# Four small first lots, and TensorE's later lots in a loop of two fed from a fixed place, in a kernel of field products

## What was changed

The first lots become 1, 1, 3 and 3 fields (before: 1, 4 and 3). From the end of tile 0 on, TensorE's instructions are a loop with two lots in its body. In a loop the address of a transpose's source is fixed, so ScalarE first copies x of each lot (128 x 128) to one of two fixed places. Lots of two fields at the end of a tile are taken four wide, over padding of zeros. The semaphore `filled` counts fields and no longer pieces. GpSimd keeps the same fields.

```diff
-LOTS = [1, 4, 3] + [4] * 10 + [2] + ([4] * 12 + [2]) * 3
-HEAD_LOTS = 3
+LOTS = [1, 1, 3, 3] + [4] * 10 + [2] + ([4] * 12 + [2]) * 3
+HEAD_LOTS = 4
+LOTS_PER_TILE = 13
+LEAD = HEAD_LOTS - HEAD_FIELDS // GROUP
+UNROLLED = LOTS_PER_TILE - 1 + LEAD
...
-POOL_LOTS = [2, 5]
+POOL_LOTS = [3, 6]
...
             @block.scalar
+                def copy_lot(n):
+                    group = n - LEAD
+                    col = group * P - group // LOTS_PER_TILE * (LOTS_PER_TILE * P - ROW)
+                    if n >= UNROLLED + 3:
+                        act.wait_ge(transposed, n - 1)
+                    nc.scalar.copy(x_lot[:, (n % 2) * P:(n % 2 + 1) * P],
+                                   x_sb[:, col:col + P]).then_inc(x_lot_ready, 1)
...
+                    if n >= UNROLLED and n + 2 < len(lots):
+                        copy_lot(n + 2)
                     act.wait_ge(transposed, n + 1)
...
             @block.tensor
+                def transpose(n, parity, source):
+                    pe.wait_ge(xT_ready, n - 1)
+                    nc.tensor.transpose(xT_ps[:, parity * 512:parity * 512 + P], source,
+                                        ident[:, :]).then_inc(transposed, 1)
...
+                def transpose_looped(n, parity):
+                    pe.wait_ge(x_lot_ready, n - UNROLLED)
+                    transpose(n, parity, x_lot[:, parity * P:(parity + 1) * P])
+
+                def project(n, parity, filled_before):
                     pe.wait_ge(xT_ready, n + 1)
...
+                    if filled_before is not None:
+                        pe.wait_ge(filled, filled_before)
+                    nc.tensor.matmul(proj_ps[:, bass.ds((n % BANKS) * 512, P)], xT[:, parity * P:(parity + 1) * P],
+                                     w_sb[:, bass.ds(((n - LEAD) % LOTS_PER_TILE) * P, P)],
+                                     start=True, stop=True).then_inc(projected, 1)
...
-                for n in range(len(lots)):
-                    if n + 1 < len(lots):
-                        transpose(n + 1)
...
-                    project(n)
+                behind = GROUP * (BANKS + LEAD - 1) + len(pool_fields)
+                with pe.Fori(UNROLLED, len(lots) - 2, 2) as n:
+                    transpose_looped(n + 1, (UNROLLED + 1) % 2)
+                    project(n, UNROLLED % 2, n * GROUP - behind)
+                    transpose_looped(n + 2, UNROLLED % 2)
+                    project(n + 1, (UNROLLED + 1) % 2, n * GROUP - behind + GROUP)
```

More of the change, by code:

```diff
@@ L44, in field_products_kernel @@
     pieces = [(a, b) for a, b in zip(cuts, cuts[1:]) if a not in pool_fields]
-    pieces_until = [sum(e <= b for _, e in pieces) for b in range(FIELDS + 1)]
+    filled_until = [sum(f not in pool_fields for f in range(b)) for b in range(FIELDS + 1)]
     pool_until = [sum(f < b for f in pool_fields) for b in range(FIELDS + 1)]
@@ L67, in field_products_kernel @@
         ring = sb("ring", [P, RING * ROW])
-        x_sb = sb("x_sb", [P, TILES * ROW])
-        w_sb = sb("w_sb", [P, ROW])
+        x_sb = sb("x_sb", [P, TILES * ROW + 2 * E])
+        w_sb = sb("w_sb", [P, LOTS_PER_TILE * P])
         w_first = sb("w_first", [E, HEAD_FIELDS * E])
         ident = sb("ident", [P, P])
-        xT_first = sb("xT_first", [E, HEAD_FIELDS * P])
+        early = sb("early", [P, HEAD_FIELDS * P])
+        xT_first = early[0:E, :]
+        x_lot = early[:, 0:2 * P]
+        proj_sb = early[:, 2 * P:2 * P + len(pool_fields) * E]
         xT = sb("xT", [P, 2 * P])
-        proj_sb = sb("proj_sb", [P, len(pool_fields) * E])
         xT_ps = ps("xT_ps", [P, 2 * 512])
@@ L87, in field_products_kernel @@
         w_loaded = [sem(f"w_loaded{i}") for i in range(GROUP)]
+        x_pad_zero = sem("x_pad_zero")
+        x_lot_ready = sem("x_lot_ready")
         ident_zero = sem("ident_zero")
@@ L96, in field_products_kernel @@
         stored = [sem(f"stored{s}") for s in range(IN_FLIGHT)]
-        w_fields = w_sb[:, :].rearrange("e (f g) -> e f g", g=E)
+        w_fields = w_sb[:, 0:ROW].rearrange("e (f g) -> e f g", g=E)
         w_first_fields = w_first[:, :].rearrange("e (f g) -> e f g", g=E)
@@ L118, in _ @@
                         sp.wait_ge(stored[c % IN_FLIGHT], times_stored(c - IN_FLIGHT))
-                    if pieces_until[b] > pieces_until[a]:
-                        sp.wait_ge(filled, pieces_until[b])
+                    if filled_until[b] > filled_until[a]:
+                        sp.wait_ge(filled, filled_until[b])
                     if pool_until[b] > pool_until[a]:
@@ L131, in _ @@
             def _(pool):
-                nc.gpsimd.memset(w_sb[:, HEAD:ROW], 0.0).then_inc(w_zero, 1)
+                nc.gpsimd.memset(w_sb[:, HEAD:LOTS_PER_TILE * P], 0.0).then_inc(w_zero, 1)
                 nc.gpsimd.memset(ident[:, :], 0.0).then_inc(ident_zero, 1)
@@ L136, in _ @@
                                         base=0, pattern=[[-1, P]], channel_multiplier=1).then_inc(ident_ready, 1)
+                nc.gpsimd.memset(x_sb[:, TILES * ROW:TILES * ROW + 2 * E], 0.0).then_inc(x_pad_zero, 1)
                 pool.wait_ge(x_head_loaded, 16)
@@ L172, in _ @@
                         .to_broadcast([P, fields, F, E]),
-                        op=ALU.mult).then_inc(filled, 1)
+                        op=ALU.mult).then_inc(filled, fields)
             @block.scalar
@@ L177, in _ @@
                 act.dma_start(w_first_fields, w_rows[:, 0:HEAD_FIELDS, :]).then_inc(w_first_loaded, 16)
+                def copy_lot(n):
[5 more added lines that the diff above has]
+                                   x_sb[:, col:col + P]).then_inc(x_lot_ready, 1)
                 for n, (a, b) in enumerate(lots):
                     half = (n % 2) * 512
+                    if n == UNROLLED:
+                        for t in range(1, TILES):
+                            act.wait_ge(x_loaded[t], 16)
+                        act.wait_ge(x_pad_zero, 1)
+                        act.wait_ge(projected, HEAD_LOTS)
+                        copy_lot(n + 1)
+                    if n >= UNROLLED and n + 2 < len(lots):
+                        copy_lot(n + 2)
                     act.wait_ge(transposed, n + 1)
@@ L187, in _ @@
                             act.wait_ge(projected, n - 1)
-                        rows = (b - a) * E
-                        nc.scalar.copy(xT[0:rows, (n % 2) * P:(n % 2 + 1) * P],
-                                       xT_ps[0:rows, half:half + P]).then_inc(xT_ready, 1)
+                        nc.scalar.copy(xT[:, (n % 2) * P:(n % 2 + 1) * P], xT_ps[:, half:half + P]).then_inc(xT_ready, 1)
                     if n - 1 in POOL_LOTS:
@@ L195, in _ @@
                         bank = ((n - 1) % BANKS) * 512
-                        act.wait_ge(projected, n)
+                        act.wait_ge(projected, max(n, HEAD_LOTS))
                         nc.scalar.copy(proj_sb[:, k:k + (pb - pa) * E],
@@ L208, in _, with transpose_first @@
             def _(pe):
-                def transpose(n):
+                def transpose_first(n):
                     a, b = lots[n]
@@ L214, in transpose @@
                         pe.wait_ge(xT_ready, n - 1)
-                    if a <= F // 2 < b:
-                        pe.wait_ge(x_tile_loaded, 16)
[L217 to L230, removed]
-                    pe.wait_ge(xT_ready, n + 1)
[L232 to L249, removed]
@@ new lines, in transpose_first, with project_first @@
+                    for i in range(b - a):
+                        last = nc.tensor.transpose(xT_ps[0:E, half + i * P:half + (i + 1) * P],
+                                                   x_sb[:, (a + i) * E:(a + i + 1) * E], ident[:, :])
+                    last.then_inc(transposed, 1)
+                def project_first(n):
+                    a, b = lots[n]
+                    pe.wait_ge(xT_ready, n + 1)
+                    for i in range(b - a):
+                        last = nc.tensor.matmul(proj_ps[:, n * 512 + i * E:n * 512 + (i + 1) * E],
+                                                xT_first[:, (a + i) * P:(a + i + 1) * P],
+                                                w_first[:, (a + i) * E:(a + i + 1) * E], start=True, stop=True)
+                    last.then_inc(projected, 1)
@@ new lines, in transpose, with transpose_written_out @@
+                def transpose(n, parity, source):
+                    pe.wait_ge(xT_ready, n - 1)
+                    nc.tensor.transpose(xT_ps[:, parity * 512:parity * 512 + P], source,
+                                        ident[:, :]).then_inc(transposed, 1)
+                def transpose_written_out(n):
+                    if n == LEAD + (F // 2) // GROUP:
+                        pe.wait_ge(x_tile_loaded, 16)
+                    if n == UNROLLED:
+                        pe.wait_ge(x_loaded[1], 16)
+                    transpose(n, n % 2, x_sb[:, (n - LEAD) * P:(n - LEAD + 1) * P])
@@ L251, in _ @@
                 pe.wait_ge(ident_ready, 1)
                 pe.wait_ge(x_head_loaded, 16)
```

(28 more changed lines are left out.)

## What the kernel has to compute

```python
proj = jnp.einsum('bfe,feg->bfg', x, w)            # (512, 50, 32)
out = proj[:, :, None, :] * x[:, None, :, :]       # (512, 50, 50, 32)
y = out.reshape(512, 2500, 32)                     # 163.84 MB
```

## Where the time went without the edit

| | before |
|---|---|
| time, median of 3 runs (range) | 393.68 us (393.67 to 394.22) |
| the profiled execution: its time, its span | 393.61 us, 391.8 us |
| DMA: bytes, mean rate over the span | 167.36 MB, 427 GB/s |
| DMA rate from 100 to 350 us | 434 GB/s, busy share 1.00 |
| busy: VectorE, TensorE, GpSimd, ScalarE | 328.1, 53.7, 26.2, 17.1 us |
| VectorE's first product starts; second starts | 6.31 us; 8.80 us, after 0.67 us of waiting for TensorE (L240) |
| first store issued | 10.65 us |
| VectorE idle until a stored chunk frees its place | 22.7 us, 14 times |

### One profiled run, no edit

How to read it: one execution, slowest core, us unless ns; L and a number is a source line. 1 busy time by engine, 2 the same in 40 slices (tenths; PEclk the granted TensorE clock), 3 DMA queues, 4 the chain that set the end, 5 groups by cost and what they waited for, 6 DMA issues and landing times.

```text
span 391.8 us, 708 instructions
## 1 busy us (share of the span) xinstructions
PE 53.7 (14%) x174; PEld 35.2 (9%) x174; DVE 328.1 (84%) x67; ACT 17.1 (4%) x60; POOL 26.2 (7%) x14
## 2 busy tenths in 40 slices
PE   5512121221111200111012112021121000000000
PEld 4401010110100100110001001010010000000000
DVE  3999999999999998898989889898988989893000
ACT  2300000000000000000000000000000000000000
POOL 1896000000000000000000000000000000000000
DMA  8999999999989989899898999999999999999996
GB/s 311 410 429 429 450 418 450 470 406 441 470 376 466 460 388 465 388 465 459 388 465 389 465 453 394 465 459 394 459 394 459 459 394 459 394 459 459 394 465 273
DMA packets 6147, 167.36 MB, mean 427 GB/s; under 512 B 2176, under 2 KB 2176, under 8 KB 2816
## 3 DMA queue, kind: packets, MB, share of 16 engines
q1 hardware_dynamic: 5872, 167.29, 99.1%
q10 hardware_dynamic: 272, 0.03, 0.1%
HBM read 3.48 MB, written 163.84 MB: 427 GB/s over the span
## 4 chain that ended last, share of the span: by engine, by line
DMA 47%; DVE 29%; issue 11%; POOL 2%; PE 2%; ACT 0%; SPq 0%; DVEq 0%; POOLq 0%
DMA out_dram<-ring 46%; DVE ring L167 29%; POOL ring L141 2%; PE proj_ps L240 1%; DMA x_sb<-in_r_inputs_dram 1%; PE xT_ps L221 1%; PE xT_ps L224 0%; ACT proj_sb L197 0%; SPq L120 0%; DVEq L162 0%; POOLq L140 0%; SPq L122 0%
## 5 line engine op out<-in xcount | busy, mean ns | idle before, releaser
L167 DVE TENSOR_TENSOR ring<-x_sb,proj_ps 128x6400 f32<-128x6400 f32 (+3 forms) x66 | 327.4, 5023 | 28.0 <-DMA out_dram<-ring 22.7
L246 PE MATMUL proj_ps<-w_sb,xT 128*128 128x128 f32 (+1 forms) x100 | 37.3, 477 | 257.2 <-DVE ring L167 256.1
L246 PEld LDWEIGHTS proj_ps<-w_sb,xT 128*128 128x128 f32 (+1 forms) x100 | 25.2, 313 | 273.8 <-issue 271.1
L141 POOL TENSOR_TENSOR ring<-x_sb,proj_sb 128x1600 f32<-128x1600 f32 x7 | 24.8, 3577 | 8.9 <-ACT proj_sb L197 8.9
L189 ACT COPY xT<-xT_ps 128x128 f32<-128x128 f32 (+1 forms) x50 | 13.2, 265 | 277.2 <-PE xT_ps L224 277.2
L224 PE MATMUL xT_ps<-ident,x_sb 128*128 128x128 f32 (+1 forms) x50 | 21.3, 427 | 0.0
L224 PEld LDWEIGHTS xT_ps<-ident,x_sb 128*128 128x128 f32 (+1 forms) x50 | 11.1, 221 | 0.5
L240 PE MATMUL proj_ps<-w_first,xT_first 32*128 32x32 f32 x16 | 4.0, 400 | 0.0
L240 PEld LDWEIGHTS proj_ps<-w_first,xT_first 32*128 32x128 f32 x16 | 3.6, 320 | 1.0 <-issue 1.0
L221 PE MATMUL xT_ps<-ident,x_sb 128*32 128x128 f32 x8 | 2.0, 410 | 4.4 <-DMA x_sb<-in_r_inputs_dram 4.4
L150 DVE MEMSET w_sb<- 128x800 f32 x1 | 0.7, 725 | 1.0 <-PEq L276 1.0
(11 more groups left out here) (1 smaller groups left out, 0.1 us busy)
## 6 DMA issues: line engine op xcount, KB each, us to landing
out_dram<-ring SPq DMA_DIRECT2D x19, 7200.0 KB, 35.5
out_dram<-ring SPq DMA_DIRECT2D x1, 6400.0 KB, 22.3
out_dram<-ring SPq DMA_DIRECT2D x1, 5600.0 KB, 15.8
out_dram<-ring SPq DMA_DIRECT2D x3, 1600.0 KB, 5.6
out_dram<-ring SPq DMA_DIRECT2D x1, 4000.0 KB, 12.4
x_sb<-in_r_inputs_dram SPq DMA_DIRECT2D x3, 800.0 KB, 7.1
out_dram<-ring SPq DMA_DIRECT2D x1, 2400.0 KB, 7.1
x_sb<-in_r_inputs_dram SPq DMA_DIRECT2D x2, 400.0 KB, 3.8
```

The lines of the kernel that those rows point to most:

```text
L141: nc.gpsimd.tensor_tensor(out=ring[:, f * ROW:(f + 1) * ROW].rearrange("p (j e) -> p j e", e=E), in0=x_sb[:, 0:ROW].rearrange("p (j e) -> ...
L167: nc.vector.tensor_tensor(out=ring[:, slot * ROW:(slot + fields) * ROW].rearrange("p (i j e) -> p i j e", i=fields, e=E), in0=x_sb[:, x_co ...
L246: last = nc.tensor.matmul(proj_ps[:, bank:bank + rows], xT[0:rows, (n % 2) * P:(n % 2 + 1) * P], w_sb[0:rows, f * E:f * E + rows], start=T ...
```

## Timing with the edit

The edit hardly moved the run time (+0.13%).

With the change the kernel takes 394.32 us (median of 20 runs, 394.15 to 394.68) against 393.73 us (median of 20, 393.52 to 394.68) for the kernel before: a ratio of 1.0013, 95% interval 1.0007 to 1.0019. It is slower by about 0.6 us, where 0.7 us less was forecast.

The account below looks back on a forecast made before the run. Stores were taken to bound the kernel; 0.2 us lost to 0.3 us gained at the start and likeliest 0.6 us gained at the end summed to 0.7 us, giving 393.0 us, with 8 chances in 10 between 391.9 and 394.1 us.

Parts of the forecast that it names:

- about 0.1 us gained at the start: First stores up to 22 us: the sum of the start, given as 0.2 us lost to 0.3 us gained.
- 0.6 us gained at the end: Last stores: the end comes 0 to 1.5 us earlier, likeliest 0.6 us, if the loop removes fetches on a late engine.
- That the stores bound the kernel: 100 to 350 us: DMA engines busy throughout at 434 GB/s, VectorE waits; TensorE's loop and ScalarE's copies off the path.
- That an earlier first store gains little: Start: first store about 1.1 us earlier than 10.65 us, but loads keep DMA engines busy from 10 to 12 us.
- That TensorE does as much work before GpSimd's lot, so that this comes 0 to 0.3 us later: Third chunk, waiting for GpSimd's second product (ends 18.2 us): equal TensorE work before it, so 0 to 0.3 us later.
- That the idle part of 20 to 22 us, about 0.5 us, stays or grows: DMA engines from 20 to 22 us: idle share 0.26 x 2 = 0.5 us, which stays or grows.
- That the loop takes away an instruction fetch that holds up a late engine, and so 0.6 us at the end: Mid-run, queue 14's two fetches, if TensorE's and on a late engine, vanish: end 0 to 1.5 us earlier, likeliest 0.6.
- the shares from 389 to 391 us: DMA busy shares at the end, 0.19 and 0.09 of 16: one or two engines finish up to 1.5 us behind.
- The way to the other side that was named: Loop's jumps or ScalarE's longer program fetch more, GpSimd's chunk 0.3 us later: about 394.7 us; slower had chance 0.12.

Follow-up runs that it names:

- the first lots alone: Kernel before with first lots of 1, 1, 3 and 3; TensorE stays written out, no copies of x: 394.08 us against 393.66 us, ratio 1.0009.
- the loop alone: The change with first lots put back to 1, 4 and 3; loop, copies of x, padded lots stay: 394.19 us against 393.66 us, ratio 1.0010.
- ScalarE's copies alone: Kernel before with ScalarE copying x of each lot from the end of tile 0 to places nobody reads: 393.73 us against 393.67 us, ratio 1.0001.

## Looking back

### Why the prediction was wrong

The kernel became slower by 0.6 us (394.32 against 393.73 us), and the forecast was 0.7 us faster. With both parts of the change in place, the main cause of the loss is the first lots: with lots of 1, 1, 3 and 3 fields GpSimd gets its first projection 0.49 us later, the third store, which needs GpSimd's second product, goes out at 18.75 instead of 18.27 us, and the DMA engines, which bound the kernel, are idle for 0.76 us before its data. With the change kept but GpSimd's lot let through 0.5 us sooner, 0.49 us of the loss was gone. The loop adds the rest, on the one DMA engine that finishes last; tried alone it cost 0.53 us, and the first lots alone 0.42 us.

In the profiled executions the kernel took 0.75 us more. Of this, 0.44 us is how much later the median of the sixteen DMA engines finished its last chunk (the first lots), and 0.31 us is what comes behind that (the loop). The forecast had about 0.1 us gained at the start and 0.6 us gained at the end. So two steps failed: the start was off by some 0.5 us, and the end, the larger miss, by some 0.9 us.

- **That the stores bound the kernel: right.** From 21 to 388 us no DMA engine was idle in any of the runs. Nothing that TensorE, ScalarE or VectorE did in that time moved the median engine: it finished at 389.24 us before and at 389.22 us with the loop alone.
- **That an earlier first store gains little: right.** It went out 1.15 us earlier (9.50 us; about 1.1 us was forecast). That closed the 0.22 us in which the engines had been idle between 9 and 12 us, and the second store was done 0.36 us sooner; but this time was lost again in the wait for the third.
- **That TensorE does as much work before GpSimd's lot, so that this comes 0 to 0.3 us later: the first step that failed.** The number of transposes and products is the same, but not what covers the waits. Before, four transposes of the second lot ran while ScalarE copied the first one; with one transpose in that place TensorE waits 0.33 us for the copy (4.81 to 5.14 us). One lot more also costs 0.21 us more in products, and the transposes 0.08 us less; with the load 0.04 us later that is 0.5 us, as measured. It came 0.49 us later, and the median engine finished 0.44 us later (389.68 against 389.24 us). With the whole change but GpSimd's lot let through 0.5 us sooner, the kernel took 393.83 us; with a fill of 1.44 us put before GpSimd's first product in the kernel before, it took 1.39 us more. So this path costs the end one for one.
- **That the idle part of 20 to 22 us, about 0.5 us, stays or grows: misread.** A low share in a short stretch was taken for idle engines. By the packets the engines of the kernel before were busy there throughout, and the third store came just in time; so any delay of it went to the end in full, and any further gain from earlier stores was out of reach.
- **That the loop takes away an instruction fetch that holds up a late engine, and so 0.6 us at the end: right that there was such a fetch, though on another queue than the one named, and wrong as to the sum; the second step that failed.** The late engine of the kernel before (1.75 us behind the median) was indeed the one that a fetch of 16,384 bytes had held up, and it is gone with the loop. But a second engine was only 0.41 us ahead of it (1.34 us behind), so no more than that was to be had; the shares from 389 to 391 us, from which the forecast was made, don't tell the two apart. And this second engine loses some 2.4 ns with each instruction executed. The change executes 306 more of them, 229 on TensorE's sequencer (the loop's register and branch instructions above all), so this engine ends 1.93 us behind (2.14 us with the loop alone), later than the one that was relieved. Its last packet is also followed by 0.13 us more until the program ends. An idle loop of 401 instructions on GpSimd, with no data moved, did the same to the kernel before (2.30 us behind, 394.29 us); ScalarE's copies alone did not (393.73 us).
- **The way to the other side that was named** (the loop's jumps or ScalarE's longer program cause more fetches, and GpSimd's chunk 0.3 us later, 394.7 us) was right in its second half only. After 20 us the kernel with the change fetched twice, the one before three times.

The parts don't add up to the whole: the first lots alone cost 0.42 us, the loop alone 0.53 us, both together 0.59 us, with intervals of up to some 0.35 us on either side. A part of the difference is in the traces: where the engines had run dry before the third store, the lag of this second engine, which grows with each chunk, ended lower. It was 1.18 us with the first lots alone and 1.17 us with the fill before GpSimd's product, against 1.34 us in the kernel before, and 1.93 us with the change (with GpSimd's lot late or let through sooner), against 2.14 us with the loop alone. So a dry start went with some 0.2 us less of this lag; why wasn't tried.

The Trainium skill, "Runtime: NRT & Kernel Launch", section "Instruction fetch mechanics", says that an engine's instructions are refilled in blocks of 16 KiB through a queue of its own, at a cost that is mostly hidden. The trace has one fetch of that size (0.93 us) and two of half the size (0.31 us each). It cost the executing engine little: beside it TensorE started a weight load about 0.24 us later than at the same place of the next lots, off the path. It cost the DMA engine more: the two store packets of 57,600 bytes beside it took 2.57 and 2.53 us instead of 2.13 us, which with the fetch itself makes 1.77 us, the lag of that engine. The same section warns that a taken branch to a target outside the two blocks held makes a new fetch; no run here shows that, as the loop's 19 turns made none: the two fetches left after 20 us are of 8,192 bytes on queue 14, as in the kernel before.

Left open is what the 2.4 ns per instruction are. The DMA engine's packets simply last longer while instructions are executed, and no packet is recorded for it. Whether this is the writing of the profiler's own records wasn't tried; if it is, a kernel that isn't profiled wouldn't pay it.

### What to carry to other kernels

Where the DMA engines are the limit, follow the first few stores one by one: the gain from issuing one earlier ends at the next that can't follow, here the one that waits for the slowest engine, and a reordering that speeds up the first product may delay the lot that gates it. Such a kernel ends with its latest DMA engine, so ask, before taking a burden from that one, how far behind it the second is. Read idle DMA time from the packets, not from shares in stretches of a microsecond or two.

### What the runs showed of the hardware

One of the sixteen DMA engines is slowed while instructions are executed; an idle loop on GpSimd shows it by itself, and TensorE's loop agrees. Its packets of 57,600 bytes take 2.13 us when little is executed, and mostly 10 to 60 ns more when ten or more instructions fall into one. The idle loop gave 2.4 ns per instruction. With the engine that has this lag last, 0.92 us passed from the last packet to the end of the span (in four executions), with the other one 0.78 to 0.79 us (in four).

TensorE's granted clock fell from 1.00 to 0.50 (2.4 to 1.2 GHz) at about 19 us in the profiled execution of the changed kernel, after TensorE had been idle since 16.2 us; in the one before it stayed at 1.00 through a similar idle stretch (17.5 to 22.6 us), and in 11 of 28 other executions of that kernel the mean was about 0.52 as well. It cost nothing: 12 runs of the changed kernel with a mean clock of about 0.52 had a median of 394.30 us, and 8 runs at 1.00 one of 394.34 us.
